# A graph network on one core: the convolution's bias products with operands of 128 rows in place of 33

**Profiler page.** The page is one execution under the profiler, slowest core; times in us unless marked ns, Lnnn a source line. Parts: engine busy times, 40 slices in busy tenths (PEclk is TensorE's granted clock), DMA queues, the critical chain, the costliest instruction groups (busy, mean ns, idle before and its releaser), DMA issues. The chain is left out here.

```text
span 5218.2 us, 77266 instructions
## 1 busy us (share of the span) xinstructions
PE 4190.0 (80%) x19647; PEld 3363.5 (64%) x19648; DVE 3184.6 (61%) x9410; ACT 1395.8 (27%) x3007; POOL 2510.2 (48%) x2508
## 2 busy tenths in 40 slices
PE   3888898887999699999766601788888788499999
PEld 2667667665777498889645500555555555399898
DVE  5444444445787655555689912666666666756655
ACT  0000000003555355555411100222222222244444
POOL 4777777774444100000068864777777777000000
PEclk8676666667999699999899955776767766699999
DMA  5333333332000100000110001333333333100000
GB/s 173 102 103 103 102 101 103 102 102 66 13 13 13 45 1 1 2 1 1 41 23 3 2 3 38 98 97 97 97 97 97 97 97 96 41 8 8 15 8 15
DMA packets 153533, 290.42 MB, mean 56 GB/s; under 512 B 52495, under 2 KB 94497, under 8 KB 153254
## 3 DMA queue, kind: packets, MB, share of 16 engines
q0 software_dynamic: 96928, 234.96, 16.3%
q1 hardware_dynamic: 56454, 53.54, 3.2%
HBM read 265.05 MB, written 22.64 MB: 55 GB/s over the span
## 5 line engine op out<-in xcount | busy, mean ns | idle before, releaser
L377 POOL DMA_INDIRECT att_rows<-projected,att_picked x880 | 903.0, 1026 | 256.1 <-issue 236.2
L377 POOL DMA_INDIRECT agg_rows<-normed,agg_picked x880 | 852.8, 969 | 256.2 <-issue 236.5
L474 PE MATMUL agg_part<-agg_rows,agg_weighted 128*128 128x256 f32 x1760 | 758.2, 575 | 0.0
L1978 PE MATMUL att_part<-att_rows,att_hot 128*128 128x260 f32 x1760 | 737.7, 561 | 1.6 <-DVE att_rows L1929 1.4
L1207 DVE TENSOR_TENSOR mix_h_lo<-mix_full,mix_h_hi 128x512 fp32r<-128x512 f32 (+1 forms) x560 | 347.2, 624 | 506.1 <-ACT mix_full L1084 504.5
L471 PEld LDWEIGHTS agg_count<-ones_col,agg_hot 128*128 128x128 f32 x1760 | 357.4, 274 | 318.3 <-issue 193.6
L1083 ACT ACTIVATE mix_h_hi<-mix_ps_h,mix_bias 128x512 fp32r<-128x512 f32 (+1 forms) x560 | 356.5, 637 | 651.1 <-PE mix_ps_h L1251 637.4
L442 DVE TENSOR_TENSOR sums<-sums,agg_part 128x256 f32 x440 | 185.2, 421 | 518.4 <-PE agg_part L474 495.3
L474 PEld LDWEIGHTS agg_part<-agg_rows,agg_weighted 128*128 128x128 f32 x1760 | 459.3, 288 | 61.3
L1978 PEld LDWEIGHTS att_part<-att_rows,att_hot 128*128 128x128 f32 x1760 | 436.7, 274 | 67.1 <-DVE att_rows L1929 3.1
L1961 PEld LDWEIGHTS att_ps_logit<-att_table,att_hot_turned 128*128 128x128 f32 x880 | 183.1, 259 | 450.3 <-issue 450.3
(11 more groups left out here) (303 smaller groups left out, 8460.3 us busy)
## 6 DMA issues: line engine op xcount, KB each, us to landing
agg_rows<-normed,agg_picked POOLq DMA_INDIRECT x880, 2.7
att_rows<-projected,att_picked POOLq DMA_INDIRECT x880, 2.8
projected<-attention_sums SPq DMA_DIRECT2D x7, 910.0 KB
nodes<-x SPq DMA_DIRECT2D x7, 896.0 KB, 11.6
normed<-nodes SPq DMA_DIRECT2D x7, 896.0 KB, 5.6
conv_x_in<-x SPq DMA_DIRECT2D x49, 128.0 KB, 2.0
out<-nodes SPq DMA_DIRECT2D x7, 896.0 KB, 4.1
maxima_got<-source_logit,maxima_picked POOLq DMA_INDIRECT x322, 2.3
```

The costliest lines, as they stand in the source:

```text
L377: pool.indirect_dma_start(rows[:, half * U + u, g, :], None, source, bass.IndirectOffsetOnAxis(picked[:, at, u * GE + g:u * GE + g + 1].bi ...
L474: last_mm = pe.matmul(part[u % 2][:, :], weighted[:, u % HOT, g, :], rows[:, u, g, :], start=(g == 0), stop=(g == GE - 1))
L1978: mm = pe.matmul(part[u % 2][:, :], hot[:, u, g, :].bitcast(F32), rows[:, u, g, :], start=(g == 0), stop=(g == GE - 1))
```

**Starting point.**

| what | value |
|---|---|
| time, median of 3 runs | 5216.43 us (5215.95 to 5224.14) |
| span of the profiled execution | 5218.2 us |
| TensorE busy, whole span | 4190.0 us (80%) |
| VectorE busy, whole span | 3184.6 us (61%) |
| ScalarE busy, whole span | 1395.8 us (27%) |
| first and last start of a bias product | 1245.7 and 1754.9 us |
| bias product of 512 columns (x98) | 493 ns median |
| bias product of 256 columns (x98) | 382 ns median |

**Task.**

```python
agg = jax.ops.segment_sum(msg, dst, num_segments=N) / deg[:, None]

def conv_layer(i):
    h = agg @ W_rel[i].T + b_rel[i] + node @ W_root[i].T
    return jax.nn.relu(_ln(node + h, ln_g[i], ln_b[i]))
out = conv_layer(0)
for i in range(1, L):                      # L = 4
    out = out + conv_layer(i)
h = jax.nn.relu(_ln(out @ W1.T + b1, mg1, mb1))
h = jax.nn.relu(_ln(h @ W2.T + b2, mg2, mb2))
```

**Change tried.** All four tensors of the bias products get 128 partitions, and the view that the bias is loaded into gets them too. It is cleared whole before rows 0 and 32 are loaded, and the matrix of ones is filled whole. So the stationary operand is now 128 rows of ones and the moving operand 128 rows, zero but for rows 0 and 32. The loads of the bias rows, the splits and the matmul call are unchanged in the text.

```diff
-        b_hi = st.sbuf("b_hi", [KB, LD + 2 * D], F32R)
-        b_rows = st.sbuf("b_rows", [KB, LD + 2 * D], F32R)
-        ones = st.sbuf("ones", [KB, P])
-        ones_r = st.sbuf("ones_r", [KB, P], F32R)
+        b_hi = st.sbuf("b_hi", [P, LD + 2 * D], F32R)
+        b_rows = st.sbuf("b_rows", [P, LD + 2 * D], F32R)
+        ones = st.sbuf("ones", [P, P])
+        ones_r = st.sbuf("ones_r", [P, P], F32R)
...
-        b_raw = input_work[0:KB, :]
+        b_raw = input_work[:, :]
```

**Effect.** New time over old: 0.9926, so faster.

The changed kernel takes 5179.64 us (median of 4 runs, 5177.2 to 5181.14) against 5216.71 us for the kernel before in the same comparison: ratio 0.9926, 95% interval 0.9912 to 0.9940. It is faster by 37 us, 0.7%, and the interval leaves no room for an equal time.

A forecast was written before the change was run, and what follows sets the result against it. TensorE was taken to bound the convolution; 1.3 us less work per pass, capped by a ScalarE-VectorE chain at about 9.2 us, gives 0.8 us per pass, 39 us over 49 passes, about 36 after ramps: 5181 us, range 5164 to 5209.

The forecast's parts named there:

- pace-maker of the convolution: In the convolution before the change: TensorE sets the pace, busy from 1400 to 1500 us, with a pass of 10.05 us.
- 0.37 us for a bias product: Around each 33-row bias product: price of changing from 128 rows to 33 and back, five products taking 0.97 us, not 0.60.
- way to no change: At the bias products: the 0.37 us belongs to a lone product after a group, whatever its rows; chance of same 0.13.
- 1.3 us per pass: TensorE's work in the convolution: falls by 1.3 us per pass over four bias products, to 8.75 us.
- 0.1 us at each of the two products beside float32 transposes: At two of the four bias products per pass, bordering float32 transposes: about 0.1 us each may stay.
- new limit of about 9.2 us per pass: In the convolution: the ScalarE and VectorE chain takes over at about 9.2 us, so 0.8 us per pass is gained.
- way to a slower kernel: In the convolution: 128-row operands lower the granted clock; 5% of roughly 500 us costs 25 us, ending at 5241; slower 0.05.
- ramp term: At the convolution's ramps: some of the 39 us gained over 49 passes is lost, leaving about 36 us.

**Why the prediction was right.**

**What bounds the kernel there.** The prediction took TensorE as the pace-maker of the convolution before the change, from its busy share of 100% at a granted clock of 1.00 and a pass of 10.05 us. That was right. With more work on TensorE alone (each 33-row product issued twice) the pass grew by 0.69 us, to 10.74, and the kernel to 5253.3 us from 5220.8 us in the same comparison.

**The main cause of the measured outcome.** A matmul over 33 rows between matmuls over 128 rows cost TensorE time twice, on the way in and on the way out; operands of 128 rows took this cost away, and the kernel became 37 us faster. The prediction read this from the distances between starts where no wait stands: 0.97 us for five 256-column products worth 0.60, so 0.37 us for a bias product. That was right. After the change the five take 0.59 us. The runs showed more than the trace before could. With 64 rows in place of 33 the kernel took 5220.2 us, as before the change; with 65 rows it took 5179.8 us, as with 128. And a second 33-row product right behind the first cost no more than its columns, 0.24 us at 512. So the time went into changing between a product of at most 64 rows and one of more, and it is this change that padding takes away. The prediction's way to no change, that a lone product behind a group costs that much whatever its rows, is ruled out by the 0.12 us that it takes with 65 or 128.

**How much TensorE gained.** Predicted were 1.3 us per pass, four times 0.37 less 0.1 us at each of the two products beside float32 transposes, which leaves TensorE 8.75 us. By the distances between starts a 512-column bias product ahead of transposes gave back 0.34 us, so about 0.03 us stays there and not 0.1. TensorE's own work fell from 10.05 to about 8.6 us, by about 1.45. Its busy time, 95% of 9.32 us or 8.85 us, shows less of a gain, because about 0.26 us of it comes with the wait that TensorE now has. This term was set too low; it did not matter, since TensorE no longer sets the pass.

**How much of it reached the end.** Predicted was a new limit of about 9.2 us per pass, set by a chain through ScalarE and VectorE: ScalarE's split of the turned tile, at the head of it, had waited 0.84 us per pass for TensorE. The measured pass is 9.32 us, that wait is gone, and TensorE waits 0.47 us per pass for VectorE instead. With the bias products left out of the changed kernel TensorE had another 0.7 us less to do, and the time stayed at 5181.0 us: that chain, not TensorE, sets the pass. This was the step that turned a gain of 1.45 us into one of 0.73.

**What the chain is made of.** This the prediction did not see. It took the 9.2 us for ScalarE's and VectorE's own work and its order. Part of them is one engine blocking the other: VectorE's six-column addition of epsilon needs 0.17 us alone and 0.71 us (median) when it meets GpSimd's 512-column addition. With that addition halved the small operation took 0.17 us again, the pass 8.81 us, and the kernel 5159.0 us. Some of this was in the kernel before too, where the small operation met GpSimd's shorter second addition in 26 of 35 passes and took 0.48 us on average. That may be why the waits of that trace gave nearly the right limit. After the change the average is 0.69 us, because the operation now comes under the longer addition. That is 0.2 us more, and the limit had been set 0.12 us too low; how the two are linked was not measured by itself.

**The clock.** The feared way to a slower kernel, a lower granted clock under fuller operands, did not come: it was 1.00, the upper of the two levels, in both kernels from 1300 to 1600 us.

**The sum.** Predicted were 5181 us within 5164 to 5209; measured were 5179.6 us. That they agree to about 1 us is partly luck. The prediction took 49 x 0.8 = 39 us for the passes and 3 us off for the ramps. Measured were 49 x 0.73 = 36 us for the passes and 38.5 us from the first to the last bias product, so the ramps added 2.5 us. A limit set 0.1 us too low and a ramp term with the wrong sign nearly cancelled.

**What to carry to other kernels.**

When a product of few rows stands between full ones, read the distances between starts ahead of it, at it and behind it, not its listed duration. If its rows are 64 or fewer (33 and 64 were measured here, 32 or fewer were not), try both operands with more than 64 rows, the added rows of one of them zero. This costs no columns, and 65 rows did as well as 128. Two such products next to each other paid for the change once. Then look for the wait for the freed engine that the others had: it tells how much of the gain reaches the end. And take what TensorE needs from the distances between starts where nothing waits, not from its busy share, which was 95% and 99.7% in kernels where a chain through other engines set the pass.

**What the runs showed of the hardware.**

- The step lies between 64 and 65 rows and is complete: 5220.2 against 5179.8 us. At a granted clock of 1.00 and 256 columns a bias product of 33 or 64 rows costs about 0.37 us more than one of 65 or 128; about 0.1 us of it falls on the group ahead, 0.2 on the product itself and 0.1 on the group behind.
- Two 33-row products in succession pay the change once: 0.66 us against 0.42 us for one, at 512 columns. The load of the stationary operand starts with the first 33-row product, and 0.11 to 0.23 us ahead of a product whose neighbour before has the same rows.
- Rows of zeros are free in time: 65 and 128 rows gave 5179.8 and 5179.6 us.
- A VectorE operation on six columns took 0.71 us in place of 0.17 while GpSimd added 512 columns, and its neighbours on VectorE, the aggregations of line 754, were not slowed. It ended 0.02 to 0.04 us behind GpSimd's addition in 38 of 38 passes. It cost 0.5 us of every pass and shows in no list of waits, only as a long duration.
- A wait of TensorE costs more than it lists: beside the 0.42 us that it stood still, the 512-column product ahead took 0.39 us in place of 0.23, and the 256-column pair behind 0.34 in place of 0.24.
